# One q, k cast moved behind the exponentials, another order of the first steps, V and gates of the last rows one pair sooner, a buffer of its own for the last gated product

## What was changed

- ScalarE: of the casts of group 1, that of j = 0 (`upper_part(it + 2, b, 1, 0)`) leaves its place ahead of the second pair's exponentials and is made at the head of the next step, beside that of j = 1. The two lower parts of group 1 on GpSimd go along.
- Start: row 0 is normalised by one operation for each row in place of two for all; steps 0 and 1 use their PSUM banks in another order; the first scores come ahead of the turn of x for step 1; the upper products of q and k of step 1 come ahead of, and behind, the turn of the first maximum; the lower part of x of step 1 is made by GpSimd, not VectorE.
- End: V and gates of step 15 are projected in the second pair of step 14; the last pair's gated product has a buffer of its own (`last_og`), and its gating comes before the residual add of the pair two before it.

```diff
+        strip_qk_banks = (first_qk_banks, [first_qk_banks[i] for i in (3, 1, 0, 2)])
+
         gn_row_ps = (work_b[:, 0:C], work_a[:, 0:C])
...
             pool.wait_ge(gn_ready, 1)
-            pool.wait_ge(first_norm, 2)
+            pool.wait_ge(first_norm, 1)
             group_norm(2, 0)
+            pool.wait_ge(xt_cut_rdy, 2)
+            nc.gpsimd.tensor_tensor(xt_lo[:, 1], xt[:], xt_cut[:], ALU.subtract).then_inc(first_xt_lo, 1)
             layer_norm(2, 0)
...
                 if from_step(it, 1) and has_next(it):
-                    lower_part(it + 1, 1 - b, 1, 1)
+                    for j in range(2):
+                        lower_part(it + 1, 1 - b, 1, j)
                 residual(it)
...
                 if has_second(it):
-                    for g, j in ((0, 0), (0, 1), (1, 0)):
-                        lower_part(it + 2, b, g, j)
+                    for j in range(2):
+                        lower_part(it + 2, b, 0, j)
...
                 act.wait_ge(qk_ps, 4 * it + 2 * g + j + 1)
-                nc.scalar.copy(qk_part[:, it, 2 * j, g], first_qk_banks[2 * g + j]).then_inc(qk_hi, 1)
+                nc.scalar.copy(qk_part[:, it, 2 * j, g], strip_qk_banks[it][2 * g + j]).then_inc(qk_hi, 1)
...
                 take_qk(2, 1, 0)
-                upper_part(2, 0, 1, 0)
                 take_qk(2, 1, 1)
...
                 if has_next(it):
-                    upper_part(it + 1, 1 - b, 1, 1)
+                    for j in range(2):
+                        upper_part(it + 1, 1 - b, 1, j)
                 if second:
                     take_xt(it + 2)
-                for half in range(2):
-                    take_v(it, b, half)
-                take_gates(it, b, 0)
-                if not second:
-                    take_gates(it, b, 1)
+                if has_next(it):
+                    for half in range(2):
+                        take_v(it, b, half)
+                    take_gates(it, b, 0)
+                    if not second:
+                        take_gates(it, b, 1)
                 for half in range(2):
...
                     take_qk(it + 2, 1, 0)
-                    upper_part(it + 2, b, 1, 0)
+                elif has_next(it):
+                    for half in range(2):
+                        take_v(it + 1, 1 - b, half)
+                    take_gates(it + 1, 1 - b, 0)
                 for half in range(2):
...
                     take_qk(it + 2, 1, 1)
+                elif has_next(it):
+                    take_gates(it + 1, 1 - b, 1)
...
-            def first_group_norm(it, gn=(gn_row[:, 0], gn_row[:, 1])):
+            def first_group_scale(it, gn=(gn_row[:, 0], gn_row[:, 1])):
                 rows = slice(ROWS * it, ROWS * (it + 1))
-
-                if it == 2:
-                    dve.wait_ge(first_norm, 2)
-                elif it > 2:
-                    dve.wait_ge(xn_ready, it - 2)
                 nc.vector.tensor_tensor(xg[:, it % 2], x_sb[:, rows, :], gn_of_channels(0, gn), ALU.mult).then_inc(
                     first_xg, 1)
+
+            def first_group_offset(it, gn=(gn_row[:, 0], gn_row[:, 1])):
                 dve.wait_ge(first_xg, 2 * it + 1)
...
             dve.wait_ge(gn_mm, 3)
-            first_group_norm(0, gn_row_ps)
+            first_group_scale(0, gn_row_ps)
+            first_group_offset(0, gn_row_ps)
             ln_stats_of(0, 0)
...
             ln_variance(0, 0)
+            powers_of_two()
             dve.wait_ge(ln_mv_ready, 1)
-            nc.vector.tensor_tensor(xn[:, 0], xg[:, 0], over_channels(ln_mv[:, 0, :, 0]), ALU.subtract).then_inc(
-                first_norm, 1)
-            powers_of_two()
             dve.wait_ge(ln_pool, 1)
-            dve.wait_ge(first_norm, 1)
-            nc.vector.tensor_tensor(xn[:, 0], xn[:, 0], over_channels(ln_rstd[:, 0]), ALU.mult).then_inc(first_norm, 1)
+            for s in range(ROWS):
+                done = nc.vector.tensor_scalar(xn[:, 0, s], xg[:, 0, s], ln_mv[:, 0, s, 0:1], ln_rstd[:, 0, s:s + 1],
+                                               ALU.subtract, ALU.mult)
+            done.then_inc(first_norm, 1)
             cut_qk_weights()
             dve.wait_ge(gn_ready, 1)
-            first_group_norm(1)
+            first_group_scale(1)
             cut_xt(0)
             first_xt_lower(0)
+            first_group_offset(1)
             ln_stats_of(1, 1)
...
                     dve.wait_ge(qk_hi, 4 * it + n + 1)
-                    nc.vector.tensor_tensor(qk_part[:, it, 2 * j + 1, g], first_qk_banks[n],
+                    nc.vector.tensor_tensor(qk_part[:, it, 2 * j + 1, g], strip_qk_banks[it][n],
                                             qk_part[:, it, 2 * j, g], ALU.subtract).then_inc(first_lo, 1)
...
             find_max(0, 0)
+            cut_xt(1)
             find_max(0, 1)
-            cut_xt(1)
             combine_max(0)
-            first_xt_lower(1)
             ln_stats_of(2, 0)
...
             invert(2 * last + 1, last_sums)
+            gate_attention(last, lb, 1, last_attn)
+            divide_by_sums(2 * last + 1, 1, last_attn, last_og)
             add_residual(last - 1, 1, 1)
-            gate_attention(last, lb, 1, last_attn)
-            divide_by_sums(2 * last + 1, 1, last_attn)
             add_residual(last, 0, 0, attn_ps[:, 0])
...
                     wait_stacked(pe, it, b)
-                for n, quads in enumerate(HALVES):
-                    if is_int(pair) and pair == 0:
-                        pe.wait_ge(raw_stats, STEPS)
-                    else:
-                        pe.wait_ge(probs_sb, 2 * pair - 1 + n)
-                    done = (strips if uses_strips(it) else stacks)(b, half, range(QUADS)[quads])
-                    done.then_inc(raw_score_ps, 1)
+                for n in range(2):
+                    pe.wait_ge(probs_sb, 2 * pair - 1 + n)
+                    raw_scores_of(it, b, half, n)
+
+            def raw_scores_of(it, b, half, n):
+                done = (strips if uses_strips(it) else stacks)(b, half, range(QUADS)[HALVES[n]])
+                done.then_inc(raw_score_ps, 1)
...
             for g in range(HG):
-                project_qk(0, 0, g)
-            pe.wait_ge(first_lo, 1)
+                first_project_qk(g)
+            pe.wait_ge(raw_stats, STEPS)
+            pe.wait_ge(qk_hi, 4)
+            pe.wait_ge(first_lo, 4)
+            raw_scores_of(0, 0, 0, 0)
             transpose_x(1, 1)
-            raw_scores(0, 0, 0)
+            raw_scores_of(0, 0, 0, 1)
             project_v(0, 0, work_a)
...
             project_v(0, 1, work_b)
+            qk_bank = strip_qk_banks[1]
+            pe.wait_ge(xt_hi_rdy, 2)
+            upper_heads(0, 0, 1, qk_bank[0])
             transpose_max(0)
+            pe.wait_ge(v_rdy, 1)
+            upper_heads(1, 0, 1, qk_bank[1])
             pe.wait_ge(consts_ready, 2)
...
             def first_step():
+                wait_xt_lower(1)
+                for j in range(2):
+                    lower_heads(j, 0, 1, qk_bank[j]).then_inc(qk_ps, 1)
                 pe.wait_ge(v_rdy, 2)
-                for g in range(HG):
-                    project_qk(1, 1, g)
+                for j in range(2):
+                    heads_of(j, 1, 1, qk_bank[2 + j]).then_inc(qk_ps, 1)
                 raw_scores(0, 0, 1)
                 for g in range(HG):
-                    pe.wait_ge(first_lo, 5 + g)
+                    pe.wait_ge(first_lo, 7)
                     project_gates(0, g, (work_b, work_a)[g])
...
                     pe.wait_ge(qk_sb, 4 * it - 1)
-                else:
-                    pe.wait_ge(gate_sb, 2 * it - 1)
-                project_v(b, 0, work_b)
-                if second:
-                    pe.wait_ge(xt_sb, it + 3)
-                elif nxt:
-                    pe.wait_ge(qk_sb, 4 * it)
-                else:
-                    pe.wait_ge(gate_sb, 2 * it)
-                project_v(b, 1, work_a)
+                    project_v(b, 0, work_b)
+                    if second:
+                        pe.wait_ge(xt_sb, it + 3)
+                    else:
+                        pe.wait_ge(qk_sb, 4 * it)
+                    project_v(b, 1, work_a)
                 transpose_max(2 * it)
-                for g in range(HG):
+                for g in range(HG if nxt else 0):
                     pe.wait_ge(v_rdy, 2 * it + 1 + g)
...
                         project_qk_part(it + 2, b, 0, j)
+                elif nxt:
+                    for half in range(2):
+                        pe.wait_ge(gate_sb, 2 * it + 1 + half)
+                        project_v(1 - b, half, (work_b, work_a)[half])
                 transpose_max(2 * it + 1)
...
                     project_qk(it + 2, b, 1)
+                elif nxt:
+                    for g in range(HG):
+                        pe.wait_ge(v_rdy, 2 * it + 3 + g)
+                        project_gates(1 - b, g, (work_b, work_a)[g])
                 shift(2 * it + 1)
...
```

(27 more changed lines are left out.)

## The computation

```python
xn = layernorm(groupnorm(x)) * ln_g + ln_b          # 64 rows x 128 tokens x 128 channels
q, k, v = xn @ Wq * 32 ** -0.5, xn @ Wk, xn @ Wv    # 8 heads of 32
attn = softmax(q @ k.T)                             # 128 x 128 for each row and head
out = (attn @ v) * sigmoid(xn @ Wg + bg)
y = x + out @ Wo + bo
```

## The kernel as it stood

| what | us |
|---|---|
| median of 3 runs | 312.68 |
| the runs | 311.84 to 312.69 |
| the profiled execution, time | 312.05 |
| the profiled execution, span | 310.2 |
| PE busy | 274.2 (88%) |
| DVE busy | 247.4 (80%) |
| ACT busy | 195.2 (63%) |
| POOL busy | 196.4 (63%) |

### Profiler output for the unedited kernel

The page is one execution under the profiler, slowest core; times in us unless marked ns, Lnnn a source line. Parts: engine busy times, 40 slices in busy tenths (PEclk is TensorE's granted clock), DMA queues, the critical chain, the costliest instruction groups (busy, mean ns, idle before and its releaser), DMA issues.

```text
span 310.2 us, 10734 instructions
## 1 busy us (share of the span) xinstructions
PE 274.2 (88%) x4194; PEld 221.9 (72%) x4194; DVE 247.4 (80%) x542; ACT 195.2 (63%) x288; POOL 196.4 (63%) x179
## 2 busy tenths in 40 slices
PE   2688568899999999999999999999999999995975
PEld 2566456587777787777777777878787878784864
DVE  1497878498898989898988888888888776776775
ACT  0101456786777777777786868687878787862520
POOL 8103467899878787878878796969696754440000
PEclk9997999999999999999999999999999999999978
DMA  5970000037575748383838383838484757666001
GB/s 157 299 178 2 1 0 2 2 80 175 125 167 133 181 115 203 90 203 92 203 90 203 89 203 91 202 94 200 105 188 116 170 137 165 146 150 159 19 19 53
DMA packets 34601, 38.84 MB, mean 125 GB/s; under 512 B 4880, under 2 KB 21904, under 8 KB 34576
## 3 DMA queue, kind: packets, MB, share of 16 engines
q1 hardware_dynamic: 33168, 37.77, 51.2%
q10 hardware_dynamic: 1408, 0.72, 0.8%
HBM read 4.92 MB, written 4.19 MB: 29 GB/s over the span
## 4 chain that ended last, share of the span: by engine, by line
PE 26%; POOL 18%; DVE 16%; ACT 14%; issue 13%; SPq 6%; DMA 5%; POOLq 0%; ACTq 0%; DVEq 0%
ACT probs L483 9%; SPq L273 6%; PE work_a L909 5%; PE sum_ps L1033 5%; POOL qk_part L385 5%; POOL ln_rstd L364 4%; PE score_ps L975 4%; DVE xt_cut L581 4%; POOL xn L375 4%; POOL xn L372 4%; DMA x_sb<-in_x 3%; ACT xt L441 3%; DVE og L732 2%; DMA stack<-qk_part 2%; PE sum_ps L1007 2%
## 5 line engine op out<-in xcount | busy, mean ns | idle before, releaser
L385 POOL TENSOR_TENSOR qk_part<-qk,qk_part 128x512 f16<-128x512 f32 x56 | 64.0, 1167 | 37.9 <-ACT qk_part L458 37.9
L694 DVE TRANSPOSE_TENSOR_REDUCE row_max<-score_ps 128x32 bf16<-128x1024 f32 x64 | 76.2, 1228 | 5.6 <-PE score_ps L965 2.2
L483 ACT ACTIVATE probs<-score_ps,exp_scale 128x1024 f32<-128x1024 f32 x64 | 67.7, 1109 | 14.5 <-PE score_ps L993 14.5
L975 PE MATMUL score_ps<-stack 128*128 128x128 f16 x448 | 32.4, 220 | 5.0 <-ACT probs L483 3.1
L975 PEld LDWEIGHTS score_ps<-stack 128*128 128x128 f16 x448 | 25.1, 98 | 13.3 <-ACT probs L483 8.0
L1007 PE MATMUL sum_ps<-probs,sum_cols 128*32 128x128 f32 x992 | 34.4, 280 | 0.0
L458 ACT CAST qk_part<-qk 128x512 f16<-128x512 f32 x56 | 33.3, 620 | 0.9
L1022 PE MATMUL attn_ps<-probs,v_sb 128*32 128x128 f32 x992 | 33.5, 277 | 0.0
L1033 PE MATMUL sum_ps<-wo_sb,og 128*128 128x128 f32 x240 | 33.4, 282 | 0.0
L712 DVE STREAM_TRANSPOSE sum_t<-sum_ps 128x128 f32<-128x128 f32 x31 | 9.8, 316 | 25.3 <-PE sum_ps L1007 25.3
L1033 PEld LDWEIGHTS sum_ps<-wo_sb,og 128*128 128x128 f32 x240 | 29.1, 192 | 0.3 <-DVE og L732 0.2
(11 more groups left out here) (156 smaller groups left out, 620.5 us busy)
## 6 DMA issues: line engine op xcount, KB each, us to landing
stack<-qk_part SPq DMA_DIRECT2D x224, 128.0 KB, 2.4
out<-y_sb SPq DMA_DIRECT2D x32, 128.0 KB, 1.9
x_sb<-in_x SPq DMA_DIRECT2D x7, 512.0 KB, 8.3
x_sb<-in_x SPq DMA_DIRECT2D x2, 256.0 KB, 5.9
w_sb<-in_L_conv_Wkv ACTq DMA_DIRECT2D x1, 256.0 KB, 7.4
w_sb<-in_L_conv_Wq ACTq DMA_DIRECT2D x1, 128.0 KB, 6.6
w_sb<-in_L_conv_Wg ACTq DMA_DIRECT2D x1, 128.0 KB, 7.1
wo_sb<-in_L_conv_Wo ACTq DMA_DIRECT2D x1, 128.0 KB, 7.0
```

What stands on the lines that cost most here:

```text
L385: nc.gpsimd.tensor_tensor(qk_part[:, b, 2 * j + 1, g], qk[:, g, j], qk_part[:, b, 2 * j, g], ALU.subtract).then_inc(qk_lo, 1)
L483: nc.scalar.activation(probs[:, pb, HALVES[half]], score_ps[:, HALVES[half]], ACT.Exp, scale=exp_scale[:, 1:2]).then_inc(probs_sb, 1)
L694: nc.vector.tensor_reduce(row_max[:, quads, 0:SUM_BLOCKS], score_ps[:, quads].rearrange("p r k (c t) -> p r (k c) t", c=SUB), AX.X, ALU.ma ...
L975: done = nc.tensor.matmul(score_ps[:, r, k], stack[:, b, r, 1, g, tok], stack[:, b, r, 0, g, tok], start=k == 0, stop=False, skip_group_ch ...
```

## On the chip

Change in run time: -1.1%.

The changed kernel takes 310.98 us (median of 20 runs, 307.16 to 313.34) against 312.69 before (median of 20 runs, 311.26 to 315.94). The ratio, taken without the runs more than 1.5% above the fastest of their kernel (five of the changed kernel, one of the kernel before), is 0.9893, with a 95% interval of 0.9857 to 0.9929: faster by about 1.1%, or 3.3 us. The medians of all runs are 1.7 us apart, or 0.5%. The profiled execution of the changed kernel took 307.3 us with a span of 305.5 us, against 312.05 and 310.2 before.

The account below looks back on a forecast made before the run. The prediction took the loop to be bound by a ring through PE, DVE and ACT, with the moved cast on it. Loop, start and end: 312.7 - 3.3 + 0.5 - 0.8 = 309.1 us; predicted 309.3, range 306.6 to 314.2.

Parts of the forecast that it names:

- two terms: Loop and start: the loop was to gain 3.3 us in all, the start to lose 0.5 us.
- a small one: Tail after the last pair: the reordered tail was to gain about 0.4 us.
- a ring: Loop: shift, exponentials, next pair's scores, maximum and shift run through PE, DVE and ACT; the moved cast stands on it.
- One cast on ScalarE: Loop, before the second pair's exponentials: without it they start about 0.48 us sooner, at most 5.3 us over steps 2 to 12.
- The loop's size: Steps 2 to 12: of at most 5.3 us, 0.3 us a step was counted, 3.3 us in all.
- The waits: Loop: DVE's small SBUF operations wait for GpSimd's running one, partly on the ring, so 0.3 us a step was counted.
- The start: First maximum's turn: behind a product needing step 1's upper part of x; 0.5 us lost, carried by step 2's stack.
- The wait came as told: Start: the turn waits behind a product for the upper part of x, ready only at 46.52 before; turn then at 45.53.
- The return: Start: the shorter chain ahead of the first maximum's turn was to gain about 1 us, spent on the wait and product.
- The end: Step 15 and tail: 0.4 us from the shift and about as much from the reordered tail, 0.8 us in the sum.
- the forecast effect: Step 15: its shift stood at 290.94 with the maximum ready at 290.31, gates between; 0.4 us was to be gained.
- The second half: End of the kernel: the reordered tail was to gain about as much as step 15's 0.4 us.

## Review

### Why the prediction was right in its direction, and which of its terms missed

The prediction was faster, 309.3 us, range 306.6 to 314.2. The median is 310.98 and lies in the range; the ratio of the times, 0.9893, makes it faster by 1.1%, or 3.3 us, where 3.4 were forecast. That these two agree so closely is in part luck: two terms missed by more than a microsecond in opposite directions, a small one had the wrong sign, and the medians of all runs are only 1.7 us apart. The terms add up to 309.1; for the 0.2 us up to 309.3 the prediction gives no reason.

**Main cause.** In each step of four rows the work runs in a ring through TensorE, VectorE and ScalarE: the shift (TensorE subtracts the maximum of a pair of rows from its scores), the exponentials, the scores of the next pair, their maximum, the next shift. One cast on ScalarE stood between the shift of the step's second pair and its exponentials. The prediction named it and priced it at 0.48 us. In the profiles the exponentials start 0.44 us after that shift instead of 0.91, while the stretch ahead of the shift, from the exponentials of the first pair, stays as it was (6.97 us, 6.99 before). With this cast and its lower part on GpSimd moved, and nothing else changed, the kernel took 306.77 us (ratio 0.9848, 0.9800 to 0.9897), and ten steps of the loop took 155.06 us instead of 159.32. With everything changed but the cast it took 314.26 us (ratio 1.0103, 1.0022 to 1.0184), and ten steps took 159.48 us. So the cast brings the whole gain, and the rest of the change together loses time.

**The loop's size missed.** The prediction counted 0.3 us a step and 3.3 in all, since GpSimd's later lower part would make VectorE's small operations wait on the ring. The trace shows 0.425 us a step, and 5.3 from pair 2 to pair 27 of the 32 pairs. The waits did move: the cut of x fell from 1.35 to 0.47 us, and the variance of the layer norm rose from 0.18 to 0.68 us, ending with GpSimd's residual add at 148.5. But the maximum of the next pair was ready at 149.04 and its shift started at 149.44, behind the gate products on TensorE. The wait ended before the ring needed it; from the second pair's exponentials to that shift it is 7.67 us, and 7.58 before. The prediction had the wait right and did not check whether VectorE was last at the meeting. The Trainium skill, SBUF — State Buffer, section "SBUF: two separate sides", says that VectorE and GpSimd share a pair of ports as an exclusive lock: of a VectorE operation that needs the pair and one of GpSimd, the one that starts first has it for the whole instruction. The trace agrees: the residual add had started at 147.20, the small operation at 147.83, and both ended at 148.5.

**The start missed.** The prediction said that the turn of the first maximum (a transpose on TensorE between two steps of VectorE) would stand behind a product that needs the upper part of x, and counted 0.5 us lost, since a shorter chain ahead of it would give back about 1 us. The wait came as told: TensorE sat idle for 1.19 us, and the turn started 2.17 us after the last product of V. The return did not come. Counted from the second matmul that spreads the group statistics to the first exponentials, the old start takes 19.54 us at full clock and the new one 21.13: 1.6 us lost, not 0.5. The first half of the scores did start sooner after that matmul (13.54 us against 14.51), but the row maxima of the second half, which now stands behind the turn of x for the next step, ended only 0.07 us sooner (17.93 us, with everything changed but the cast, against 18.00 before). Then the turn waited for ScalarE's cast of x, which stood behind two copies of V in its program. In the profiled execution a spell of half clock added 1.2 us more.

**The end.** The prediction gave 0.4 us to V and gates made sooner and about as much to the new order of the tail. From pair 27 to pair 31 the time fell from 29.45 to 28.45 us. Of this, 0.57 us is the forecast effect: the shift of step 15 now starts 0.06 us after its maximum instead of 0.63. The other 0.43 us the prediction did not name: the scores of step 15 start 16.71 us after the exponentials of pair 27 instead of 17.14, and no idle time of TensorE's matmuls stands ahead of them, where they waited 1.36 us for the stack of q and k before. The moved products hold up the second shift of step 14 (0.73 us behind its maximum, 0.05 before), but in time that TensorE spent on that wait; why the stack is there sooner was not shown. The second half had the wrong sign: the last add waits 1.59 us for the store of the buffer it writes, since that buffer's own add was moved behind the gating. With the old order put back, the last add starts 8.33 us after the last exponentials instead of 8.67.

**What stays open.** At like clock the terms read from the profiles are -5.3 + 1.6 - 1.0 + 0.3 = -4.4 us, an estimate, inside what the interval of the ratio allows (-4.5 to -2.2). How often a kernel falls to half clock at its start was not settled. Of the changed kernel's 20 runs the six with a mean clock of 0.989 or more took 307.16 to 309.66 us, and the six at 0.969 or less 311.56 to 313.34. The old start met half clock as well: with the cast alone moved its granted clock was 0.50 from 44 to 46 us, and the first exponentials came 20.59 us after the second statistics matmul. The kernel before shows a spread as well (311.26 to 315.94 us), so the runs do not tell whether the new start falls more often.

### What to carry to other kernels

Find the operation that stands, by program order alone, between a producer and the engine everyone waits for, and move it to where that engine has slack; 0.48 us of waiting at one place was worth 0.425 in each step. A wait counts only if its engine arrives last at the next meeting, so read the later arrival before pricing it. Before you move work ahead in an in-order program, look at what that work itself waits for, and at which buffer a moved writer shares with a later one.

### What the runs showed of the hardware that was not expected

TensorE's clock in the start is not a property of the program alone. The changed kernel and the kernel with everything but the cast have the same program up to the first exponentials. In the first the granted clock was 0.77 from 42 to 44 us and 0.50 from 44 to 46, the 1.2 GHz level. In the second, whose stretches stand here, it stayed at 1.00, although TensorE had been about as busy before:

```profile
38.00:40.00 2.00, 0.66 (x3) 0.19 (x1) 2.00 (x4) 1.20 (x3) 1.92 (x3) 1.00 0.00 0
40.00:42.00 2.00, 1.49 (x36) 1.34 (x36) 0.75 (x2) 0.00 (x0) 2.00 (x2) 1.00 0.03 8
42.00:44.00 2.00, 2.00 (x41) 1.80 (x40) 1.85 (x3) 0.78 (x1) 1.56 (x3) 1.00 0.00 0
44.00:46.00 2.00, 0.81 (x8) 0.60 (x6) 0.90 (x1) 1.69 (x3) 1.10 (x1) 1.00 0.00 0
```

TensorE (the second number of each row, after the length of the stretch) was busy for 0.66 and 1.49 us from 38 to 42 us, beside 0.70 and 1.44 in the changed kernel, and the first exponentials differ by 1.22 us (21.13 against 22.35 from the second statistics matmul). The Trainium skill, TensorE: Matmul & The Clock Gate, section "What's actually happening", says that the window in which activity is judged runs freely and does not start with the kernel. These two profiles agree with that: the same program met two clocks.
